# A Mamba-2 layer and a small mixture of experts on one core: VectorE's and ScalarE's work put in another order within even and odd steps

## The chip, the cores and the metric

The kernel runs on 1 core of one Trainium2 chip. The metric is the device time of one execution in microseconds (us), the median of repeated runs. Before the change it is 1826.11 us (3 runs, 1826.06 to 1827.46).

## The reference

Two sequences of 512 tokens with 512 features. First a Mamba-2 layer on the normalised input, added to the input; then a linear layer with low-rank experts (two of eight picked for each token) on the normalised sum, added again.

```python
proj = hidden_states @ in_proj_w.T                 # gate 8192, hBC 8192 + 2048, dt 128
hBC = silu(causal_conv(hBC, taps=4) + conv_b)      # hs (128 heads x 64), B, C (8 groups x 128)
dt = softplus(dt + dt_bias);  A_cs = cumsum(A * dt)            # in chunks of 128 tokens
Y_diag = (C B^T * exp(A_cs_l - A_cs_s)) @ (hs * dt)            # within a chunk
states = B^T @ (hs * dt * decay);  state[c] = state[c-1] * chunk_decay + states[c]
Y_off  = (C @ state[c-1]) * exp(A_cs)
y = (Y_diag + Y_off + D * hs) * silu(gate)
out = (y * rsqrt(mean(y^2 over a group)) * norm_weight) @ out_proj_w.T
```

Everything is float32. The large products are made of three products of rounded parts (high x high, high x low, low x high).

## The kernel before

The 8192 inner channels are 64 tiles of 128 channels (two heads of 64). A tile n has group g = n % 8. For each of the two sequences (batch rows, `for b in range(NB)`) a first phase (`bc_steps`) makes dt, the decays and the B and C matrices of the 8 groups; then `steps` runs over the tiles. A step k works on seven tiles at different stages at once, from `tq` = k+4 down to `tc` = k-2: weights loaded (tq), split and hs projected (tp = k+3), convolution and gate (ta = k+2), x times dt and the mask (tx = k+1), the states and y from them (tb = k), y's sum, gating and splitting (ty = k-1), output product (tc = k-2). A step is even or odd as tb.n is.

Each engine has a program written out by hand, in the order in which it is to work, and waits on semaphores (`done`, `wait_ge`) for what others make. Nothing plans the order: an instruction that waits holds all that follow it on its engine.

TensorE in an even step: transposes of hs of tx into bank_c (line 996), the new states of tb into bank_b (`project_input`, 1107), output product of tc into acc (1140 to 1142), product of C with the states (`project_state`, 1125, waits for the carries), gate projection of ta into bank_c (987, waits until ScalarE has read bank_c for x_dt and x_dec), hs projection of tp into bank_a (987, waits for the three taps on bank_a). An odd step begins with the masked products of two tiles (`y_diag`, 1116): that of ty into bank_b, that of tb into bank_d; then it goes on as the even one. Its `project_input` also waits for `skip` of ty, which reads bank_b.

VectorE in a step: in odd ones two times `skip` (D * hs + y from a bank, line 817); y's sum (841, y1 + y2) and its product with the gate, yg (848); tap 1 of the convolution of ta (`tap`, 759), four `carry` instructions (801, the state passed from chunk to chunk, needs ScalarE's copy of the first state), taps 2 and 3; y_lo (874); the mask of tx times C B^T in two halves (`mix`, 823); y2 (897); two scans that make the decaying mask of ta (`fall_off`, 811). Where a group ends `join_group` (696) adds the accumulated output to xacc, and between tiles 20 and 33 the layer norm of what comes next is worked in.

ScalarE: first tap with the bias (`first_tap`, 534), x times dt (eight instructions, `by_head`, 550), copy of the first state (571), x_dec (six, 550), wo_hi (584), y_hi (587), silu of the convolution, hs (597), silu of the gate, sg (600), square of yg (610, 612), rounding of the next weights, w_hi (528).

GpSimd: wlo (373, the low part of the weights of tp; waits for the hs projection before it), wo_lo (392, waits for wo_hi), sqacc (407, adds the squares). SyncE issues the transfers and is not touched.

Of the kernel before, what the change touches and what calls it, by code (L numbers as in the profile page):

```python
# [7 lines left out]
ACT = mybir.ActivationFunctionType  # L8
ALU = mybir.AluOpType
AX_X = mybir.AxisListType.X  # L10

P = 128


def preln_mamba2_moe_kernel(nc, x_d, wmain_d, wbc_d, wdt_d, par_d, bcpar_d, head_d, wo_d,
# [10 lines left out]
    NB, NT = x_d.shape[0], x_d.shape[1]  # L26
# [4 lines left out]
    NG = wbc_d.shape[0]  # L31
# [6 lines left out]
    EPS = 1e-5  # L38
    SCALING = 32.0 / RANK
    NS = NT - 1  # L40
    TAP3, BIAS, SKIP, NORMW = 3, 4, 5, 6
    assert T == 512 and HID == 512 and NG == 8 and NR == 8 and NH == P

    with ExitStack() as ctx:
# [159 lines left out]
        def done(eng, name, i, each=1, part=None):  # L204

            if i >= 0:
                eng.wait_ge(s[name], i * each + (part or each))
# [207 lines left out]
        def _(act):  # L415
            v = nc.scalar
# [42 lines left out]
            for b in range(NB):  # L459
# [71 lines left out]
                def first_tap(ta):  # L531
                    done(act, "hs_pe", ta.i)
                    hp = par[:, ta.n, :]
                    v.activation(u[:], bank_a[:], ACT.Identity, scale=hp[:, TAP3:TAP3 + 1],  # L534
                                 bias=hp[:, BIAS:BIAS + 1]).then_inc(s["u0"], 1)

                def feed_columns(t):

                    x_high(b + 1, t)
                    if b + 1 == NB and t < 2:  # L540
                        done(act, "w_lo", (b + 1) * NTILE - 1)
                        x_full(0, t)
# [11 lines left out]
                def step(tq, tp, ta, tx, tb, ty, tc):  # L554
                    if ta and ta.n >= 1:

                        done(act, "silu", ta.i - 1)
                        first_tap(ta)
                    if tx:

                        if tx.n == 0:
                            act.wait_ge(s["dt_tables"], b * 2 + 2)
                            act.wait_ge(s["dt_v"], b * 10 + 10)
                        done(act, "tr_pe", tx.i)
                        by_head(x_dt[:, tx.q], dt_tok, tx, NT).then_inc(s["x_dt_done"], 1)
                    if tb and not tx:
                        feed_columns(1)
                    if tb:

                        done(act, "state_pe", tb.i)  # L570
                        v.activation(state[:, 0, :], bank_b[:, 0:P], ACT.Copy).then_inc(s["state_first"], 1)
                    if tx:
                        if tb:
                            done(act, "state_pe", tb.i)
                        by_head(x_dec, decay, tx, NS).then_inc(s["x_dec_done"], 1)
                    if tb and not ta:
                        feed_columns(0 if tx else 2)
                    if ty and not tb:
                        feed_columns(3)
                    if ty:  # L580

                        act.wait_ge(s[f"wo_in{ty.q}"], (ty.pair + 1) * 16)
                        done(act, "out_pe", ty.i - 2)
                        v.activation(wo_split[:, ty.q, 0], woraw[:, ty.q, :], ACT.Copy).then_inc(s["wo_hi"], 1)  # L584

                        done(act, "y_gated", ty.i)
                        v.activation(y_split[:, ty.q, 0], yg[:], ACT.Copy,
                                     scale=par[:, ty.n, NORMW:NORMW + 1]).then_inc(s["y_hi"], 1)
                    if ta:

                        if ta.n < 2:

                            act.wait_ge(s["bc_g"], b * NG + (NG - 1 + ta.n))
                        else:
                            done(act, "y_skip", ta.i - 3)
                        done(act, "conv", ta.i, 3)
                        v.activation(hs[:, ta.third, :], u[:], ACT.Silu).then_inc(s["silu"], 1)  # L597

                        done(act, "gate_pe", ta.i)
                        v.activation(sg[:, ta.third, :], bank_c[:], ACT.Silu).then_inc(s["sgate"], 1)  # L600
                    if tb and not tx and b + 1 == NB:
                        act.wait_ge(s["base_in"], 16)
                        done(act, "gate_pe", tb.i)
                        v.activation(w_base_hi, w_base, ACT.Copy).then_inc(s["f_whi"], 1)
                    if ty:

                        done(act, "sq_acc", ty.i - 1)
                        if ty.g == 0:
                            done(act, "ssq_pe", ty.group - 1)
                            v.activation(sqacc[:], yg[:], ACT.Square).then_inc(s["y_sq"], 1)  # L610
                        else:
                            v.activation(sq[:], yg[:], ACT.Square).then_inc(s["y_sq"], 1)  # L612
                    if ty and not tb and b + 1 == NB:
                        x_full(0, 2)
                        x_full(0, 3)
                    if tq and tq.n >= 2:

                        round_weights(tq)
                    if tx and not tp and tx.n >= NTILE - 2 and b + 1 < NB:

                        round_bc(b + 1, tx.n - (NTILE - 2), (b + 1) * (NG // 2))
# [19 lines left out]
        def _(dve):  # L641
# [39 lines left out]
            def x_low(m, t):  # L681

                dve.wait_ge(s["ln_hi"], m * NT + (t + 1))
                if m == NB and t < 2:
                    dve.wait_ge(s["f_xt"], t + 1)
                v.tensor_tensor(xlo[:, :, t * P:(t + 1) * P], chunks(norm_bank(m, t), 0, KC),
                                xhi[:, :, t * P:(t + 1) * P].bitcast(F32), ALU.subtract).then_inc(s["ln_lo"], 1)
# [27 lines left out]
            for b in range(NB):  # L715
# [37 lines left out]
                def tap(ta, lag):  # L753
                    if lag == 1:
                        done(dve, "u0", ta.i)
                    else:
                        done(dve, "conv", ta.i, 3, lag - 1)
                    hp = par[:, ta.n, :]
                    v.scalar_tensor_tensor(out=u[:, lag:T], in0=bank_a[:, 0:T - lag],  # L759
                                           scalar=hp[:, TAP3 - lag:TAP3 - lag + 1], in1=u[:, lag:T],  # L760
                                           op0=ALU.mult, op1=ALU.add).then_inc(s["conv"], 1)
# [52 lines left out]
                def skip(tile, bank):  # L814
                    done(dve, "ydiag_pe", tile.i)
                    done(dve, "y_gated", tile.i - 2)
                    v.scalar_tensor_tensor(out=y1[:, tile.q, :], in0=hs[:, tile.third, :],  # L817
                                           scalar=par[:, tile.n, SKIP:SKIP + 1], in1=bank[:],
                                           op0=ALU.mult, op1=ALU.add).then_inc(s["y_skip"], 1)
# [6 lines left out]
                def step(tq, tp, ta, tx, tb, ty, tc):  # L826
# [8 lines left out]
                    if tb and tb.n % 2:  # L835
                        skip(ty, bank_b)
                        skip(tb, bank_d)
                    if ty:
                        done(dve, "y_off", ty.i)
                        done(dve, "y_skip", ty.i)  # L840
                        v.tensor_tensor(y1[:, ty.q, P:T], y1[:, ty.q, P:T], y2[:], ALU.add).then_inc(s["y_sum"], 1)  # L841

                        done(dve, "y_sum", ty.i)
                        done(dve, "sgate", ty.i)
                        done(dve, "y_hi", ty.i - 1)
                        done(dve, "y_sq", ty.i - 1)
                        done(dve, "y_lo", ty.i - 1)
                        v.tensor_tensor(yg[:], y1[:, ty.q, :], sg[:, ty.third, :], ALU.mult).then_inc(s["y_gated"], 1)  # L848
# [10 lines left out]
                    if tb and tb.n == 24:  # L859

                        norm_scale(b + 1)
                    if conv:
                        tap(ta, 1)
                    if tb:
                        carry(tb, 1)
                        carry(tb, 2)
                    if tb and not ta:
                        x_low(b + 1, 0 if tx else 1)
                    if conv:
                        tap(ta, 2)  # L870
                        tap(ta, 3)
                    if ty:
                        done(dve, "y_hi", ty.i)
                        v.scalar_tensor_tensor(out=y_split[:, ty.q, 1], in0=yg[:],  # L874
# [6 lines left out]
                    if ty and not tb and b + 1 == NB:  # L881
                        dve.wait_ge(s["f_whi"], 1)
                        v.tensor_tensor(w_base_lo, w_base, w_base_hi.bitcast(F32), ALU.subtract)\
                            .then_inc(s["f_wlo"], 1)
                    if tc and tc.g == NG - 1:
                        done(dve, "ssq_pe", tc.group)
                        v.tensor_scalar(ms[:], bank_d[:, 0:NT], 1.0 / (NG * P), EPS, ALU.mult, ALU.add)\
                            .then_inc(s["ms_done"], 1)
                    if tx and tx.n >= 2:
                        mix(tx, 0)  # L890
                        mix(tx, 1)
                    if tb:

                        done(dve, "yoff_pe", tb.i)
# [444 lines left out]
```

## Time and profile before

| | |
|---|---|
| median of 3 runs | 1826.11 us |
| profiled execution, its own time | 1827.73 us |
| its span | 1826.0 us |
| PE busy (matmul / weight load) | 1671.0 us (92%) / 1377.7 us (75%) |
| DVE busy | 1592.3 us (87%) |
| ACT / POOL busy | 1089.2 us (60%) / 764.0 us (42%) |
| mean granted TensorE clock | 0.97 of full speed |
| DMA | 210.92 MB, 116 GB/s |
| chain that ended last | PE 43%, DVE 42%, issue 13% |

PE is TensorE, DVE VectorE, ACT ScalarE, POOL GpSimd. Busy time counts matmuls by modelled ends, and an instruction held by another engine counts as busy, so a busy share near 100% is not an engine at its peak. The profile is one execution, 1.6 us longer than the median.

### The profile page before, as it was taken

What the parts mean: (1) busy time and instruction counts of PE and PEld (TensorE: products, weight loads), DVE (VectorE), ACT (ScalarE), POOL (GpSimd) and SP (SyncE); (2) the same over time, 40 slices, a digit from 0 to 9 for tenths busy, and PEclk for the clock granted to TensorE, in tenths of its full rate; (3) what the DMA queues carried; (4) which work ended last, traced back from release to release, by engine and by line L of the source; (5) the groups of instructions that cost most, each with busy time, mean ns of one, the idle gap of its engine ahead of it and who ended that gap; (6) DMA issues with size and microseconds to landing.
All of it is one profiled execution on the core that took longest, in us unless ns stands there. A gap on an engine that the chain in (4) does not pass through costs nothing.

```text
span 1826.0 us, 29026 instructions
## 1 busy us (share of the span) xinstructions
PE 1671.0 (92%) x9728; PEld 1377.7 (75%) x9728; DVE 1592.3 (87%) x2383; ACT 1089.2 (60%) x2975; POOL 764.0 (42%) x431
## 2 busy tenths in 40 slices
PE   8999999989999999999898999999889999999989
PEld 6877777777777777777687777777777777777867
DVE  6888999889898889898777988898889889898986
ACT  6656666655665656655466656566556656566651
POOL 3434444433444444443433444444344444444420
PEclk9999999999999999999999999999999999999999
DMA  4444334443444434433135444443334344344321
GB/s 140 126 133 127 121 118 128 111 122 106 127 114 126 127 115 124 113 121 106 40 110 141 116 124 127 121 124 115 112 111 124 110 128 128 113 126 120 104 75 47
DMA packets 101556, 210.92 MB, mean 116 GB/s; under 512 B 13600, under 2 KB 30624, under 8 KB 101280
## 3 DMA queue, kind: packets, MB, share of 16 engines
q1 hardware_dynamic: 101408, 209.06, 38.9%
q8 instruction: 79, 1.29, 0.3%
q14 instruction: 69, 0.57, 0.1%
HBM read 205.87 MB, written 3.15 MB: 114 GB/s over the span
## 4 chain that ended last, share of the span: by engine, by line
PE 43%; DVE 42%; issue 13%; ACT 1%; DVEq 1%; DMA 0%; POOL 0%; SPq 0%; ACTq 0%; POOLq 0%
PE bank_c L987 13%; PE bank_a L987 12%; DVE y L841 9%; DVE u L759 9%; DVE fall L811 8%; DVE state L801 6%; PE bank_b L1125 4%; PE bank_b L1116 4%; PE bank_d L1116 3%; DVE m_t L823 3%; PE acc L987 3%; DVE y_split L874 2%; DVE xacc L696 2%; PE bank_b L987 1%; DVE yg L848 1%
## 5 line engine op out<-in xcount | busy, mean ns | idle before, releaser
L373 POOL TENSOR_TENSOR wlo<-wraw,whi 128x1024 fp32r<-128x1024 f32 x128 | 337.2, 2634 | 122.3 <-PE bank_a L987 104.7
L407 POOL TENSOR_TENSOR sqacc<-sqacc,sq 128x512 f32<-128x512 f32 x112 | 186.0, 1661 | 481.1 <-ACT sq L612 481.1
L811 DVE TENSOR_TENSOR_SCAN fall<-fade_row,ident 128x512 f32<-128x512 f32 x256 | 341.2, 1373 | 1.0 <-POOL m_t L346 1.0
L392 POOL TENSOR_TENSOR wo_split<-woraw,wo_split 128x512 fp32r<-128x512 f32 x128 | 165.1, 1290 | 333.2 <-ACT wo_split L584 333.2
L759 DVE SCALAR_TENSOR_TENSOR u<-bank_a,par,u 128x511 f32<-128x511 f32 (+2 forms) x384 | 286.0, 745 | 12.7 <-ACT u L534 8.1
L550 ACT ACTIVATE x_dt<-bank_c,dt_tok 128x64 f32<-128x64 f32 x992 | 216.6, 333 | 102.1 <-PE bank_c L996 102.1
L1125 PE MATMUL bank_b<-c_res,state 128*128 128x128 f32 x768 | 123.3, 299 | 131.0 <-DVE state L801 131.0
L600 ACT ACTIVATE sg<-bank_c 128x512 f32<-128x512 f32 x128 | 76.9, 600 | 260.0 <-PE bank_c L987 260.0
L987 PE MATMUL bank_c<-xhi,whi 128*128 128x512 f32 x512 | 230.0, 449 | 0.0
L1125 PEld LDWEIGHTS bank_b<-c_res,state 128*128 128x128 f32 x768 | 101.9, 200 | 167.5 <-DVE state L801 166.3
L987 PE MATMUL bank_c<-xhi,wlo 128*128 128x512 f32 x512 | 215.1, 420 | 0.0
L987 PE MATMUL bank_c<-xlo,whi 128*128 128x512 f32 x512 | 215.0, 420 | 0.0
L987 PE MATMUL bank_a<-xhi,whi 128*128 128x512 f32 x544 | 213.6, 393 | 0.4 <-DVE u L759 0.4
L1140 PE MATMUL acc<-wo_split,y_split 128*128 128x512 f32 x512 | 211.4, 413 | 1.7 <-DVE y_split L874 1.7
L987 PE MATMUL bank_a<-xhi,wlo 128*128 128x512 f32 x544 | 212.0, 390 | 0.0
L987 PE MATMUL bank_a<-xlo,whi 128*128 128x512 f32 x544 | 211.8, 389 | 0.0
L1142 PE MATMUL acc<-wo_split,y_split 128*128 128x512 f32 x512 | 200.5, 392 | 0.0
L1141 PE MATMUL acc<-wo_split,y_split 128*128 128x512 f32 x512 | 199.5, 390 | 0.0
L597 ACT ACTIVATE hs<-u 128x512 f32<-128x512 f32 x128 | 81.2, 634 | 165.1 <-DVE u L759 165.1
L841 DVE TENSOR_TENSOR y<-y 128x384 f32<-128x384 f32 x128 | 176.4, 1378 | 0.1
L550 ACT ACTIVATE x_dec<-bank_c,decay 128x64 f32<-128x64 f32 x744 | 174.3, 400 | 0.0
L817 DVE SCALAR_TENSOR_TENSOR y<-hs,par,bank_b 128x512 f32<-128x512 f32 x64 | 47.8, 747 | 141.0 <-PE bank_b L1116 141.0
(253 smaller groups left out, 3489.7 us busy)
## 6 DMA issues: line engine op xcount, KB each, us to landing
wraw<-in_wmain_dram SPq DMA_DIRECT2D x128, 512.0 KB, 4.3
fade_row<-fade_scratch SPq DMA_DIRECT2D x256, 256.0 KB, 4.4
woraw<-in_wo_dram SPq DMA_DIRECT2D x128, 256.0 KB, 2.7
sdo<-exp_acs_scratch SPq DMA_DIRECT2D x256, 96.0 KB, 4.3
wraw<-in_wbc_dram SPq DMA_DIRECT2D x16, 512.0 KB, 3.5
out_dram<-xacc SPq DMA_DIRECT2D x8, 256.0 KB, 2.0
xacc<-in_x_dram SPq DMA_DIRECT2D x4, 256.0 KB, 3.9
xacc<-in_x_dram SPq DMA_DIRECT2D x1, 1024.0 KB, 8.4
```

What stands on the lines that cost most here:

```text
L373: v.tensor_tensor(wlo[:, tp.q].rearrange("p a k c -> p (a k c)"), wraw[:, tp.q, :], whi[:, tp.q].rearrange("p a k c -> p (a k c)").bitcast ...
L392: v.tensor_tensor(wo_split[:, ty.q, 1], woraw[:, ty.q, :], wo_split[:, ty.q, 0].bitcast(F32), ALU.subtract).then_inc(s["wo_lo"], 1)
L407: v.tensor_tensor(sqacc[:], sqacc[:], sq[:], ALU.add).then_inc(s["sq_acc"], 1)
L550: last = v.activation(out[:, c, ch], bank[:, c * P + i * HD:c * P + (i + 1) * HD], ACT.Copy, scale=head_column(table, tile, c, i))
L759: v.scalar_tensor_tensor(out=u[:, lag:T], in0=bank_a[:, 0:T - lag], scalar=hp[:, TAP3 - lag:TAP3 - lag + 1], in1=u[:, lag:T], op0=ALU.mult ...
L811: v.tensor_tensor_scan(fall[:, i], fade_row[:, ta.q, i], ident4[:], 0.0, ALU.mult, ALU.add)\
L841: v.tensor_tensor(y1[:, ty.q, P:T], y1[:, ty.q, P:T], y2[:], ALU.add).then_inc(s["y_sum"], 1)
L987: last = v.matmul(out, a(k), c(k), start=start and k == 0 and j == 0, stop=stop and k == KC - 1 and j == 2)
L1125: last = v.matmul(bank_b[:, c * P:(c + 1) * P], state[:, c - 1, :], c_res[:, tb.g, c * P:(c + 1) * P], start=True, stop=True)
L1140: v.matmul(acc[t][:], yhi[:, tok], wohi, start=tc.g == 0, stop=False)
L1141: v.matmul(acc[t][:], yhi[:, tok], wolo, start=False, stop=False)
L1142: last = v.matmul(acc[t][:], ylo[:, tok], wohi, start=False, stop=tc.g == NG - 1)
```

## The change

Instructions, operands and semaphores stay. On ScalarE the copy of the first state becomes a function and stands ahead of x times dt in even steps (behind it in odd ones, as before); hs's silu stands ahead of y_hi, and the gate's silu behind the square. On VectorE the taps and carries stand ahead of y's sum: in even steps tap 1, carries, taps 2 and 3; in odd steps all three taps, then the carries. `ms` and the two mixes stand ahead of y_lo. TensorE's, GpSimd's and SyncE's programs are the same.

```diff
@@ scalar @@
+                def first_state(tb):
+                    done(act, "state_pe", tb.i)
+                    v.activation(state[:, 0, :], bank_b[:, 0:P], ACT.Copy).then_inc(s["state_first"], 1)
...
+                    if tb and tb.n % 2 == 0:
+                        first_state(tb)
                     if tx:
...
                         by_head(x_dt[:, tx.q], dt_tok, tx, NT).then_inc(s["x_dt_done"], 1)
                     if tb and not tx:
                         feed_columns(1)
-                    if tb:
-                        done(act, "state_pe", tb.i)
-                        v.activation(state[:, 0, :], bank_b[:, 0:P], ACT.Copy).then_inc(s["state_first"], 1)
+                    if tb and tb.n % 2:
+                        first_state(tb)
...
-                        done(act, "y_gated", ty.i)
-                        v.activation(y_split[:, ty.q, 0], yg[:], ACT.Copy,
-                                     scale=par[:, ty.n, NORMW:NORMW + 1]).then_inc(s["y_hi"], 1)
                     if ta:
...
                         v.activation(hs[:, ta.third, :], u[:], ACT.Silu).then_inc(s["silu"], 1)
-                        done(act, "gate_pe", ta.i)
-                        v.activation(sg[:, ta.third, :], bank_c[:], ACT.Silu).then_inc(s["sgate"], 1)
+                    if ty:
+                        done(act, "y_gated", ty.i)
+                        v.activation(y_split[:, ty.q, 0], yg[:], ACT.Copy,
+                                     scale=par[:, ty.n, NORMW:NORMW + 1]).then_inc(s["y_hi"], 1)
...
                             v.activation(sq[:], yg[:], ACT.Square).then_inc(s["y_sq"], 1)
+                    if ta:
+                        done(act, "gate_pe", ta.i)
+                        v.activation(sg[:, ta.third, :], bank_c[:], ACT.Silu).then_inc(s["sgate"], 1)
@@ vector @@
                         skip(tb, bank_d)
+                    if conv:
+                        tap(ta, 1)
+                        if tb and tb.n % 2:
+                            tap(ta, 2)
+                            tap(ta, 3)
+                    if tb:
+                        carry(tb, 1)
+                        carry(tb, 2)
+                    if conv and not (tb and tb.n % 2):
+                        tap(ta, 2)
+                        tap(ta, 3)
+                    if tb and not ta:
+                        x_low(b + 1, 0 if tx else 1)
                     if ty:
                         done(dve, "y_off", ty.i)
...
-                    if conv:
-                        tap(ta, 1)
-                    if tb:
-                        carry(tb, 1)
-                        carry(tb, 2)
-                    if tb and not ta:
-                        x_low(b + 1, 0 if tx else 1)
-                    if conv:
-                        tap(ta, 2)
-                        tap(ta, 3)
+                    if tc and tc.g == NG - 1:
+                        done(dve, "ssq_pe", tc.group)
+                        v.tensor_scalar(ms[:], bank_d[:, 0:NT], 1.0 / (NG * P), EPS, ALU.mult, ALU.add)\
+                            .then_inc(s["ms_done"], 1)
+                    if tx and tx.n >= 2:
+                        mix(tx, 0)
+                        mix(tx, 1)
                     if ty:
                         done(dve, "y_hi", ty.i)
...
-                    if tc and tc.g == NG - 1:
-                        done(dve, "ssq_pe", tc.group)
...
-                    if tx and tx.n >= 2:
-                        mix(tx, 0)
-                        mix(tx, 1)
```

## Rows read from the trace of the kernel before

**Rows 1.** Waits: engine, line, releaser: us in total, times, longest us
```profile
PE bank_b L1125 <- DVE state L801: 131.0, 72, 3.6
```

**Rows 2.** Timeline of TensorE: start us, us, operation, [idle before, releaser]
```profile
114.45 0.60 PE L996 MATMUL bank_c<-ident,hs 128*128 128x128 f32 x4
...
124.69 1.09 PE L1116 MATMUL bank_b<-m_t,x_dt 128*64 128x128 f32 x16
...
531.68 1.09 PE L1116 MATMUL bank_b<-m_t,x_dt 128*64 128x128 f32 x16
...
543.71 0.60 PE L996 MATMUL bank_c<-ident,hs 128*128 128x128 f32 x4
544.14 0.83 PE L1107 MATMUL bank_b<-x_dec,b_res 128*128 128x128 f32 x6
544.73 0.48 PE L1140 MATMUL acc<-wo_split,y_split 128*128 128x512 f32 x1
...
549.78 0.49 PE L1125 MATMUL bank_b<-c_res,state 128*128 128x128 f32 x2 [2.07 <-DVE state L801]
```

**Rows 3.** Chain that ended last, gate projections in it: start us, us, what
```profile
168.10 4.34 PE bank_c L987 x12
...
194.14 2.77 PE bank_c L987 x12
...
1739.06 4.04 PE bank_c L987 x12
```

**Rows 4.** Timeline of VectorE, one early row and parts of three steps
```profile
113.03 0.53 DVE L841 TENSOR_TENSOR y<-y 128x384 f32<-128x384 f32 x1
...
500.45 1.52 DVE L759 SCALAR_TENSOR_TENSOR u<-bank_a,par,u 128x510 f32<-128x510 f32 x2
501.89 0.74 DVE L874 SCALAR_TENSOR_TENSOR y_split<-yg,par,y_split 128x512 fp32r<-128x512 f32 x1
502.56 1.29 DVE L823 TENSOR_TENSOR m_t<-fall,g_res 128x512 f32<-128x512 f32 x2
503.76 0.55 DVE L897 TENSOR_TENSOR y<-bank_b,sdo 128x384 f32<-128x384 f32 x1
504.23 2.33 DVE L811 TENSOR_TENSOR_SCAN fall<-fade_row,ident 128x512 f32<-128x512 f32 x2
...
532.83 0.75 DVE L817 SCALAR_TENSOR_TENSOR y<-hs,par,bank_b 128x512 f32<-128x512 f32 x1 [1.52 <-PE bank_b L1116]
...
541.46 3.38 DVE L811 TENSOR_TENSOR_SCAN fall<-fade_row,ident 128x512 f32<-128x512 f32 x2
544.76 2.68 DVE L841 TENSOR_TENSOR y<-y 128x384 f32<-128x384 f32 x1
...
548.09 0.74 DVE L759 SCALAR_TENSOR_TENSOR u<-bank_a,par,u 128x511 f32<-128x511 f32 x1
548.75 0.97 DVE L801 SCALAR_TENSOR_TENSOR state<-state,chunk_decay,bank_b 128x64 f32<-128x64 f32 x4
```

**Rows 5.** Timeline of GpSimd in the same stretch
```profile
505.52 2.12 POOL L407 TENSOR_TENSOR sqacc<-sqacc,sq 128x512 f32<-128x512 f32 x1 [5.03 <-ACT sq L612]
...
542.38 1.39 POOL L407 TENSOR_TENSOR sqacc<-sqacc,sq 128x512 f32<-128x512 f32 x1 [3.06 <-ACT sq L612]
543.95 3.08 POOL L373 TENSOR_TENSOR wlo<-wraw,whi 128x1024 fp32r<-128x1024 f32 x1 [0.19 <-PE bank_a L987]
548.38 1.27 POOL L392 TENSOR_TENSOR wo_split<-woraw,wo_split 128x512 fp32r<-128x512 f32 x1 [1.35 <-ACT wo_split L584]
```

**Rows 6.** Timeline of ScalarE in the even step that begins at 543.71
```profile
543.97 0.78 ACT L534 ACTIVATE u<-bank_a,par 128x512 f32<-128x512 f32 x1 [0.72 <-PE bank_a L987]
544.65 1.74 ACT L550 ACTIVATE x_dt<-bank_c,dt_tok 128x64 f32<-128x64 f32 x8
546.22 0.33 ACT L571 ACTIVATE state<-bank_b 128x128 f32<-128x128 f32 x1
546.38 1.41 ACT L550 ACTIVATE x_dec<-bank_c,decay 128x64 f32<-128x64 f32 x6
547.56 0.75 ACT L584 ACTIVATE wo_split<-woraw 128x512 fp32r<-128x512 f32 x1
```

More of the change, by code:

```diff
@@ L884, in step @@
                             .then_inc(s["f_wlo"], 1)
-                    if tc and tc.g == NG - 1:
-                        done(dve, "ssq_pe", tc.group)
-                        v.tensor_scalar(ms[:], bank_d[:, 0:NT], 1.0 / (NG * P), EPS, ALU.mult, ALU.add)\
-                            .then_inc(s["ms_done"], 1)
-                    if tx and tx.n >= 2:
-                        mix(tx, 0)
-                        mix(tx, 1)
                     if tb:
```

## The prediction

> **What bounds the kernel now.** I read the totals of waits first, then TensorE's timeline to find where in a step the waits are, then VectorE, ScalarE and GpSimd over the same microseconds. The largest wait of TensorE is the one of line 1125, the product with the states, for VectorE's carries (line 801): 131.0 us in 72 places [rows 1]. I call T the moment at which TensorE starts the transposes of an even step. One such step runs from 543.71 to the next first y product. Its transposes start at T, the new states' product at T+0.43, the output product at T+1.02, and its 12 matmuls last 2.8 us, so the states' product could start at T+3.84. It starts at 549.78, T+6.07, after 2.07 us idle [rows 2]. The even step at 114.45 was held only 0.07 us and took 10.24 us (to 124.69), so an even step without a wait takes 10.17 us. The odd step from 531.68 to 543.71 took 12.03 us and TensorE waited for nothing in it [rows 2]. Two steps without waits would be 22.2 us. From the first even step of a batch row to its last there are 29 pairs of steps: 114.45 to 844.33 and 998.74 to 1731.76, so 25.17 and 25.28 us a pair.
>
> The second cost of the same wait is the clock. After 24 of these waits the gate product behind it (12 matmuls) took 3.4 to 4.9 us and not 2.75 to 2.77; the first and the last of the 24 are shown, with one that kept its time [rows 3]. Those are matmuls at TensorE's lower level, 1.2 GHz, against 2.4 GHz. Of the 33 even steps with 2.04 to 2.12 us idle, like the one of [rows 2], 16 were followed by it; of those with 1.5 us idle none.
>
> Why VectorE is late is to be seen in its own rows. In the even step the addition that makes y's sum starts at 544.76 and takes 2.68 us, where an undisturbed one takes 0.53 [rows 4]. It ends 0.41 us after GpSimd's wlo subtraction (543.95 to 547.03) [rows 5]. Scans, products with two operands in SBUF and GpSimd's operations take turns in this way: of the pair of scans at 541.46 the second was held until sqacc (542.38 to 543.77) was over, and the pair took 3.38 us where the pair at 504.23 took 2.33. The taps, the carries, `skip` and y2 read one operand from PSUM and keep their durations beside GpSimd. So VectorE spends the 2.1 us of wlo waiting ahead of yg, a tap and the carries.
>
> **What the change does, step by step (even step).** Nothing is added or removed, and SyncE and GpSimd keep their order. VectorE runs tap 1, the carries and taps 2 and 3 first, all of which pass beside wlo. Its tap 1 can start when u is there, T+0.26+0.78, so T+1.07 [rows 6]. ScalarE copies the first state before x times dt: the new states' product ends at T+1.26, so copy from about T+1.33 to T+1.66. No row shows this wait in a full step; the nearest hand-over from TensorE to ScalarE (u at T+0.26) bounds it at 0 to 0.2 us, and 1.1 us of slack hides either. Carries from T+1.73, done T+2.70: 1.1 us before TensorE needs them at T+3.84. The stall of even steps goes. x times dt then starts at T+1.49 (it took 1.57 to the next operation), x_dec at T+3.07 and ends T+4.48 (1.41), which holds the gate product by under 0.05 us; it starts at T+4.53. Hence the next odd step starts at T+10.17 to 10.2. ScalarE's other moves cost nothing: hs needs tap 3 (T+4.15), y_hi and the square need yg (T+5.3), and only sgate, now last, needs the gate product (T+7.4), so each stands in the order in which its input comes. If one came late, the next would have 0.5 to 0.7 us of slack.
>
> What is late next? Taps 2 and 3 take 1.44 us from T+2.62 [rows 4]. Then comes, without a break, everything that takes turns with GpSimd: y's sum at T+4.06 (0.58 to yg, at 0.53 plus 0.05), yg at T+4.64 (0.61), two mixes (1.20), y_lo (0.67), then y2 (0.47, PSUM) and two scans 1.14 apart. Undisturbed, the second scan would start at T+8.73. But two GpSimd operations become ready inside it. wo_lo: ScalarE's wo_hi runs T+4.25 to T+5.00, GpSimd starts 0.07 later [rows 5, 6], during yg, and takes its 1.27 us after it. sqacc: y_hi and the square follow yg, so it is ready at about T+6.6, takes 1.39. Each costs VectorE its duration less 0.3 us (the row of 541.46: 1.05 for 1.39), 0.97 and 1.09; whichever of the two engines wins a single turn, the total stays. Second scan: T+8.73+2.06 = T+10.8. GpSimd's next wlo is released by the hs product, at T+10.17+0.15 to 0.2, T+10.35, while the first scan runs. Who gets the turn is read from two rows: GpSimd at 542.38 won against a scan due at 542.60 (0.22 later), GpSimd at 505.52 lost against one that began at 505.37. Here wlo is ahead by 0.4 us, so wlo wins. It starts when the first scan ends (T+10.8), ends 2.2 us later (547.03 against a scan that ended 544.84), T+13.0, and the second scan ends at T+14.1. VectorE's `skip` in the odd step, which could start 1.15 us after the first y product (531.68 to 532.83), T+11.3, starts at T+14.0.
>
> **Odd step.** TensorE's product into bank_b waits for that `skip`: it starts at T+14.8, not T+12.57, 2.2 us late, 2.05 of it idle. VectorE has `skip` twice, three taps (2.23) and the carries (0.97) from T+14.0: done T+18.5 (the three taps stand where y's sum, yg and tap 1 stood, 2.1 us in either order, so here the carries gain nothing), so the states' product starts at T+18.6 (TensorE's own work would allow T+18.2); with 0.64 to the gate product, 2.84 and 2.73 for the two projections the next T is at T+24.80. y_lo, now behind the mixes, is done at T+22.1, 3.7 us ahead of the output product that needs it. In this step y's sum meets wo_lo, and the first scan meets sqacc (0.6 us); the scans are done at T+25.5, 0.4 us before the next tap 1, so the next even step begins as this one did. Pair: **24.80 us**, and with 25.17 before only 0.4 won: the stall has gone from one product in the even step to another in the odd step.
>
> The odd steps in which a group of eight tiles ends hold the squares (0.8 us on TensorE, of which 0.4 fill the wait above), and their joins (1.4 us on VectorE) push the following scans by 0.74: 1.15 us for each of 7 in a row. Clock: an idle of 2.05 us is the length after which half of the waits lost it. Here it has short matmuls on both sides, so I take 0.55 of the pairs, and all 7 with the longer idle. Price: the output product at 1.2 GHz is 1.57 us longer (4.34 less 2.77), less the 0.4 of the wait behind it: 1.16. A row: 29 x 24.80 + 7 x 1.15 + 0.55 x 22 x 1.16 + 7 x 1.16 = 719.2 + 8.1 + 14.0 + 8.1 = 749.4, against 729.9 and 733.0: +36. The last even step of each row loses its stall and slow gate, -3.7 each: -7. The steps with the layer norm's small operations: +2 each row. Sum **+33**. The profiled execution took 1827.73 us (span 1826.0), 1.6 over the median of 1826.11; I add to the median: **1859 us**.
>
> The Trainium skill, page "SBUF — State Buffer", section "Who interferes with whom", says that VectorE with two SBUF inputs and a GpSimd operation that reads SBUF exclude each other for the whole instruction, and that issue order decides. It speaks against this change, since the order in which VectorE meets GpSimd is all that it alters. Read per instruction the trace agrees (the second of two scans at 541.46 lost its turn) and the pair is 24.80 us; if two scans back to back kept the turn, the pair would be the 22.65 us of the first rival.
>
> **Rivals.** (1) The second scan wins over wlo in the even step. It decides at 0.2 us or less between wlo's start and the scan's: my chain of ten VectorE durations has to be 0.2 us too long, or the gate product 0.2 us later. Then the scans end at T+11.95, `skip` at T+12.6, in time, and with it the carries of the odd step at T+16.4; 6.21 us behind that (0.64, 2.84, 2.73) the next T is at T+22.65. Row: 29 x 22.65 + 7 x 0.45 = 660 (0.45 is the squares' 0.8 less a wait of 0.35), so 143 us less for both rows, no clock loss: 1680 us. For it: the margin is small against such a chain. Against: the durations repeat within 0.02 us all through the trace. (2) wlo wins, but the clock is kept in the odd step's wait, since the work before it is another: 44 us less than the forecast, 1815 us. For it: 17 of 33 kept it. Against: they had 12 long matmuls straight before. With every pair losing it, the time is 1882. (3) The change does not move the wait: the copy of the first state or u is what holds the carries, within 0.2% of before. Against: u is there at T+1.04 and the carries now start at T+5.04 [rows 4, 6].
>
> **How the numbers follow.** Forecast 0.62 (own range 1835 to 1885); rival 2 0.18, of which 0.11 faster and 0.05 the same; rival 1 0.17; rival 3 0.01; the rest 0.02 slower. Within 0.2% is what a measurement of this kernel can't tell from no change (1822.5 to 1829.8). Faster 0.28, same 0.06, slower 0.66. The range 1806 to 1892 leaves out rival 1 and a little at both ends.
>
> **What would show it.** Right: no wait of line 1125 for line 801 in even steps; y's sum at 0.53 to 0.55 in them; in even steps a pair of scans of some 4.5 us; waits of line 1107 for `skip` (line of y1) of 2 us in 60 odd steps; output products of 4.3 us in half of them. Wrong: scans of 2.33 us in even steps with wlo 3.3 us long behind them (rival 1), or a pair of steps of 24.8 us with output products of 2.8 us (rival 2).

## The result and the profile after

The changed kernel takes 1881.32 us (median, 1880.72 to 1882.13), beside 1826.09 us for the kernel before; the ratio is 1.0305, 95% interval 1.0287 to 1.0323. It is 3% slower. The profiled execution took 1880.72 us with a span of 1879.0 us, against 1827.73 and 1826.0, and the mean granted clock is 0.963 of full speed, against 0.97.

From the first even step of a batch row to the last, 29 pairs of steps, the two rows now take 760.7 and 763.7 us, where they took 729.9 and 733.0: 61.5 us more. The two last even steps, 14.0 us each before, take 10.2: 7.6 less. All that lies outside these stretches adds up to 0.9 less, so the profiled executions differ by 53.0 us (the medians by 55.2). In line numbers of the new file `skip` is 824, y's sum 861, yg 868, the scans 818, the new states' product 1117, the states' product 1135.

The totals of waits (engine, line, releaser: us in total, times, longest us), to set against [rows 1]:

```profile
PE bank_b L1117 <- DVE y L824: 139.3, 60, 2.9
...
PE bank_b L1135 <- DVE state L808: 17.0, 10, 2.7
```

The 131.0 us for the carries have become 17.0, and a wait of 139.3 us has appeared in the odd steps, for `skip`. The groups of lines (busy us, mean ns of one, idle before) show where VectorE has its time now:

```profile
L818 DVE TENSOR_TENSOR_SCAN fall<-fade_row,ident 128x512 f32<-128x512 f32 x256 | 466.1, 1859 | 1.0 <-POOL m_t L346 1.0
...
L830 DVE TENSOR_TENSOR m_t<-fall,g_res 128x512 f32<-128x512 f32 x248 | 259.3, 1086 | 0.0
...
L861 DVE TENSOR_TENSOR y<-y 128x384 f32<-128x384 f32 x128 | 110.0, 859 | 0.1
```

In the kernel before these were

```profile
L811 DVE TENSOR_TENSOR_SCAN fall<-fade_row,ident 128x512 f32<-128x512 f32 x256 | 341.2, 1373 | 1.0 <-POOL m_t L346 1.0
...
L841 DVE TENSOR_TENSOR y<-y 128x384 f32<-128x384 f32 x128 | 176.4, 1378 | 0.1
L823 DVE TENSOR_TENSOR m_t<-fall,g_res 128x512 f32<-128x512 f32 x248 | 163.5, 700 | 0.0
```

So 66 us of held time left y's sum, 125 came to the scans and 96 to the mixes, with the same operations. One even step, T = 505.44, on VectorE (start us, us, operation), which answers to [rows 4]:

```profile
509.51 0.55 DVE L861 TENSOR_TENSOR y<-y 128x384 f32<-128x384 f32 x1
510.09 0.69 DVE L868 TENSOR_TENSOR yg<-y,sg 128x512 f32<-128x512 f32 x1
510.70 3.50 DVE L830 TENSOR_TENSOR m_t<-fall,g_res 128x512 f32<-128x512 f32 x2
514.12 0.74 DVE L891 SCALAR_TENSOR_TENSOR y_split<-yg,par,y_split 128x512 fp32r<-128x512 f32 x1
514.78 0.55 DVE L907 TENSOR_TENSOR y<-bank_b,sdo 128x384 f32<-128x384 f32 x1
515.25 4.44 DVE L818 TENSOR_TENSOR_SCAN fall<-fade_row,ident 128x512 f32<-128x512 f32 x2
519.61 0.72 DVE L824 SCALAR_TENSOR_TENSOR y<-hs,par,bank_b 128x512 f32<-128x512 f32 x1
```

and GpSimd in the same step (compare [rows 5]):

```profile
510.49 1.46 POOL L392 TENSOR_TENSOR wo_split<-woraw,wo_split 128x512 fp32r<-128x512 f32 x1 [2.42 <-ACT wo_split L589]
512.14 1.50 POOL L407 TENSOR_TENSOR sqacc<-sqacc,sq 128x512 f32<-128x512 f32 x1 [0.20 <-ACT sq L615]
515.77 2.83 POOL L373 TENSOR_TENSOR wlo<-wraw,whi 128x1024 fp32r<-128x1024 f32 x1 [2.13 <-PE bank_a L997]
```

y's sum is undisturbed (0.55). The pair of mixes takes 3.50 us instead of 1.28, held by wo_lo and by sqacc. The scans start at T+9.81; wlo starts at T+10.33, takes the turn at the end of the first scan and holds the second until its own end at 518.60: 4.44 us for the pair, and `skip` comes at T+14.17. TensorE in the odd step behind it (compare [rows 2]):

```profile
515.62 1.09 PE L1126 MATMUL bank_b<-m_t,x_dt 128*64 128x128 f32 x16
...
517.52 0.66 PE L1006 MATMUL bank_c<-ident,hs 128*128 128x128 f32 x4
...
520.47 0.91 PE L1117 MATMUL bank_b<-x_dec,b_res 128*128 128x128 f32 x6 [2.30 <-DVE y L824]
```

The even step takes 10.18 us without any wait; the odd one 14.80 where the clock holds, and 16.1 where it does not (the one shown ends a group of tiles and takes 15.40). The clock is in the windows of busy time (stretch, its length, busy us of each engine with counts, granted clock, DMA), of the output products of the odd steps at 515.62 and 567.88:

```profile
520.40:524.50 4.10, 4.03 (x24) 3.57 (x24) 3.99 (x9) 2.55 (x9) 0.98 (x1) 1.00 0.84 159
...
575.00:578.00 3.00, 3.00 (x11) 2.33 (x11) 2.93 (x7) 1.21 (x3) 1.28 (x1) 0.68 0.83 274
```

The 0.68 is a mean over the stretch; from 574 to 576 it is 0.50, the lower of TensorE's two levels (1.2 GHz against 2.4). Of 58 odd steps 37 have the slow output product (matmuls 0.43 us apart and not 0.23), all behind the wait for `skip`; the slow gate products of even steps [rows 3], 24 before, are gone.

### The profile page after: what moved, and what is told of

Same layout as the page of the kernel before. It is cut to its first block, busy times and chain, and to the rows that moved or that the text cites. A ratio compares the mean times of both kernels' runs of the same rounds, so it can differ in the third digit from the quotient of the medians.

```text
span 1879.0 us, 29026 instructions
## 1 busy us (share of the span) xinstructions
PE 1690.6 (90%) x9728; PEld 1398.3 (74%) x9728; DVE 1736.0 (92%) x2383; ACT 1097.2 (58%) x2975; POOL 773.7 (41%) x431
## 4 chain that ended last, share of the span: by engine, by line
DVE 37%; PE 37%; issue 23%; ACT 3%; DVEq 0%; DMA 0%; POOL 0%; SPq 0%; ACTq 0%; POOLq 0%
PE bank_a L997 8%; DVE fall L818 8%; PE bank_c L997 7%; DVE u L766 5%; DVE state L808 4%; DVE m_t L830 4%; PE acc L1150 3%; DVE yg L868 3%; PE acc L1151 3%; PE acc L1152 3%; DVE y L861 3%; DVE y L824 3%; PE acc L997 3%; PE bank_b L1117 3%; DVE y L907 2%
## 5 line engine op out<-in xcount | busy, mean ns | idle before, releaser
L818 DVE TENSOR_TENSOR_SCAN fall<-fade_row,ident 128x512 f32<-128x512 f32 x256 | 466.1, 1859 | 1.0 <-POOL m_t L346 1.0
L830 DVE TENSOR_TENSOR m_t<-fall,g_res 128x512 f32<-128x512 f32 x248 | 259.3, 1086 | 0.0
L1117 PE MATMUL bank_b<-x_dec,b_res 128*128 128x128 f32 x768 | 119.2, 295 | 139.3 <-DVE y L824 139.3
L1150 PE MATMUL acc<-wo_split,y_split 128*128 128x512 f32 x512 | 234.5, 458 | 5.8 <-DVE y_split L891 5.8
L1151 PE MATMUL acc<-wo_split,y_split 128*128 128x512 f32 x512 | 220.2, 430 | 0.0
L1152 PE MATMUL acc<-wo_split,y_split 128*128 128x512 f32 x512 | 218.1, 426 | 0.0
L1117 PEld LDWEIGHTS bank_b<-x_dec,b_res 128*128 128x128 f32 x768 | 102.0, 202 | 152.5 <-issue 152.5
L997 PE MATMUL bank_c<-xhi,whi 128*128 128x512 f32 x512 | 213.0, 416 | 0.0
L997 PE MATMUL bank_c<-xhi,wlo 128*128 128x512 f32 x512 | 200.5, 392 | 0.0
L997 PE MATMUL bank_c<-xlo,whi 128*128 128x512 f32 x512 | 200.0, 391 | 0.0
L534 ACT ACTIVATE u<-bank_a,par 128x512 f32<-128x512 f32 x128 | 99.6, 778 | 151.0 <-PE bank_a L997 150.9
L602 ACT ACTIVATE y_split<-yg,par 128x512 fp32r<-128x512 f32 x128 | 92.9, 726 | 151.4 <-DVE yg L868 151.2
```

What stands on the lines that cost most here:

```text
L818: v.tensor_tensor_scan(fall[:, i], fade_row[:, ta.q, i], ident4[:], 0.0, ALU.mult, ALU.add)\
L830: v.tensor_tensor(m_t[:, ta.q, i], chunks(fall[:, i]), g_res[:, ta.g], ALU.mult)\
L997: last = v.matmul(out, a(k), c(k), start=start and k == 0 and j == 0, stop=stop and k == KC - 1 and j == 2)
L1117: last = v.matmul(bank_b[:, c * P:(c + 1) * P], b_res[:, tb.g, c, :], x_dec[:, c, :], start=True, stop=True)
L1150: v.matmul(acc[t][:], yhi[:, tok], wohi, start=tc.g == 0, stop=False)
L1151: v.matmul(acc[t][:], yhi[:, tok], wolo, start=False, stop=False)
```

## The experiments

**wlo behind the scans.** The changed kernel, with a wait on GpSimd.

```diff
                     if tp and tp.n >= 2:
                         done(pool, "hs_pe", tp.i - 1)
+                        if tx:
+                            done(pool, "fall_done", tx.i, 2)
                         split_weights(tp)
```

> The changed kernel with one wait more on GpSimd: wlo of a step waits until the two scans of the step before are done. No work is added. If the loss of the change is the second scan's lost turn (theory: wlo starts 0.4 us ahead of it, the scan is held 2.2 us, skip and the new states' product come late, and TensorE's clock falls behind that wait), the second scan ends at T+12.0, the odd step's product into bank_b starts about on time, and a pair of steps takes 22.65 us, not 24.97 (undisturbed clock) or 26.3 (slow clock): about 1680 us, at most 1710. If the loss lies with VectorE's order as such (rival: y's sum, yg and y_lo come too late for others, whatever GpSimd does), or if the later wlo is itself late for the hs projection, the time stays at 1860 us or more.

Measured: 1711.35 us, ratio to before 0.9368 (0.9351 to 0.9384). A pair takes 22.84 us (10.17 and 12.67), and no output or gate product in the pairs has the slow clock. VectorE, and GpSimd below it, in an even step with T = 554.96:

```profile
564.76 2.32 DVE L820 TENSOR_TENSOR_SCAN fall<-fade_row,ident 128x512 f32<-128x512 f32 x2
567.01 0.71 DVE L826 SCALAR_TENSOR_TENSOR y<-hs,par,bank_b 128x512 f32<-128x512 f32 x1
...
561.66 1.50 POOL L409 TENSOR_TENSOR sqacc<-sqacc,sq 128x512 f32<-128x512 f32 x1 [0.20 <-ACT sq L617]
567.22 2.39 POOL L373 TENSOR_TENSOR wlo<-wraw,whi 128x1024 fp32r<-128x1024 f32 x1 [4.06 <-DVE fall L820]
```

The scans start at T+9.80 as in the changed kernel and last 2.32 us and not 4.44. wlo starts 1.9 us later than it could and nobody misses it. So the 170 us between this and the changed kernel are the one lost turn and what hangs on it. The time is 1 us above the range I gave; the odd step is 12.67 us and not 12.48 (22.65 less 10.17).

**VectorE's part alone** (ScalarE as before).

> VectorE's part of the change alone, ScalarE in its order of before. The first state is then copied behind x times dt, ready at T+2.84, 1.15 us later. By the theory of turns the carries still are ready (T+3.9) when TensorE wants them (T+3.84), but all that follows on VectorE is 1.15 us later, against GpSimd's operations that stay in place: wo_lo then passes beside taps, but wlo (T+10.35) starts ahead of or within the first scan: skip at about T+14.8 and a pair of 25.6 us or more, so 1900 us or more, slower than the whole change. Rival: ScalarE's new order is what makes the change slow; then this is faster than 1881, near or below 1826.

Measured: 1776.4 us, ratio 0.9722 (0.9706 to 0.9738). This expectation fell: the half of the change that I thought harmful by itself is a gain. The scans of the even step with T = 555.94, and GpSimd:

```profile
565.30 3.37 DVE L811 TENSOR_TENSOR_SCAN fall<-fade_row,ident 128x512 f32<-128x512 f32 x2
568.60 0.71 DVE L817 SCALAR_TENSOR_TENSOR y<-hs,par,bank_b 128x512 f32<-128x512 f32 x1
...
565.41 2.18 POOL L407 TENSOR_TENSOR sqacc<-sqacc,sq 128x512 f32<-128x512 f32 x1 [3.50 <-ACT sq L612]
567.54 3.30 POOL L373 TENSOR_TENSOR wlo<-wraw,whi 128x1024 fp32r<-128x1024 f32 x1
```

I had left sqacc at T+6.6, its place in the whole change. With ScalarE's order of before the square stands behind the gate's silu, so sqacc comes at T+9.5, in the first scan. It holds the second by 1.05 us, but wlo must stand behind it in GpSimd's own queue, and when sqacc ends the scan is first. The scans take 3.37 us, `skip` is at T+12.66 and a pair takes 23.45 us; so it is in 48 of 60 even steps. In the other 12 sqacc takes the first scan's turn and wlo the second's (pairs of 5.1 to 5.3 us), and there 11 odd steps, not 37, have the slow clock. sqacc is a shield: 1.05 us paid, 2.1 us (4.44 less 2.33) avoided.

**ScalarE's part alone** (VectorE as before).

> ScalarE's part alone, VectorE in its order of before. In even steps the carries stand behind y's sum, yg and tap 1, so an earlier first state gives nothing, and x_dec ends 0.4 us later, still ahead of the gate product. By the theory of turns 1826 us within 0.5%. Rival (ScalarE's order makes the change slow): 1850 us or more.

Measured: 2013.3 us, ratio 1.1018 (1.1001 to 1.1034). This expectation fell too. The rival was right that ScalarE's order can harm; the reason I had not seen is in the waits:

```profile
DVE y_split L881 <- ACT y_split L602: 171.3, 127, 2.0
```

The change puts y_hi behind hs's silu, which waits for tap 3. In VectorE's old order y_lo, right behind tap 3, needs y_hi: 1.37 us of nothing in nearly every step. With VectorE's new order y_lo stands behind the mixes and this wait does not show. The two halves belong together in this point.

**ScalarE's part, y_hi kept.** The early first state and the early square only; the diff is against ScalarE's part.

```diff
                     if ty:
...
                         v.activation(wo_split[:, ty.q, 0], woraw[:, ty.q, :], ACT.Copy).then_inc(s["wo_hi"], 1)
+                        done(act, "y_gated", ty.i)
+                        v.activation(y_split[:, ty.q, 0], yg[:], ACT.Copy,
+                                     scale=par[:, ty.n, NORMW:NORMW + 1]).then_inc(s["y_hi"], 1)
                     if ta:
...
                         v.activation(hs[:, ta.third, :], u[:], ACT.Silu).then_inc(s["silu"], 1)
-                    if ty:
-                        done(act, "y_gated", ty.i)
-                        v.activation(y_split[:, ty.q, 0], yg[:], ACT.Copy,
-                                     scale=par[:, ty.n, NORMW:NORMW + 1]).then_inc(s["y_hi"], 1)
```

> ScalarE's part of the change without its middle edit: y_hi stays ahead of hs's silu; the early first state and the early square are in; VectorE as before. ScalarE's part alone took 2013 us, and in its trace VectorE's y_lo waits 1.37 us for y_hi in every step, since y_hi stands behind a silu that needs tap 3. If that edit is the cause, this is within 30 us of before, 1800 to 1855. If the early square (wlo finds GpSimd idle) is what costs 187 us, it stays above 1950.

Measured: 1819.88 us, ratio 0.9964 (0.9953 to 0.9974). So y_hi's place costs 193 us in VectorE's old order (2013.3 less 1819.9), and the early first state and the early square win 6 to 7 there.

**The square put back** behind the gate's silu, all else as in the change.

```diff
+                    if ta:
+                        done(act, "gate_pe", ta.i)
+                        v.activation(sg[:, ta.third, :], bank_c[:], ACT.Silu).then_inc(s["sgate"], 1)
                     if ty:
                         done(act, "sq_acc", ty.i - 1)
...
                             v.activation(sq[:], yg[:], ACT.Square).then_inc(s["y_sq"], 1)
-                    if ta:
-                        done(act, "gate_pe", ta.i)
-                        v.activation(sg[:, ta.third, :], bank_c[:], ACT.Silu).then_inc(s["sgate"], 1)
```

> The changed kernel with one pair of ScalarE instructions put back: the gate's silu stands ahead of the square again, so the square waits for the gate product. By the theory of turns it is the early square that costs: with it sqacc is over before the scans, GpSimd stands idle when the hs projection ends, and its wlo takes the turn of the second scan. With the square behind, sqacc (ready at T+8.8) falls into the first scan and holds the second by 1.05 us, wlo is queued behind sqacc and comes after the scan: scans done at T+12.1 instead of T+14.1, a pair of 22.9 to 23.3 us and no lost clock, 1700 to 1745 us. If VectorE's order alone decides (rival), 1870 us or more as before.

Measured: 1807.53 us, ratio 0.9899 (0.9884 to 0.9914): better than the changed kernel by 74 us, so the square's place matters, but far from 1745. VectorE's scans in two even steps, T = 563.40 and 588.46, and GpSimd in them:

```profile
572.39 5.36 DVE L818 TENSOR_TENSOR_SCAN fall<-fade_row,ident 128x512 f32<-128x512 f32 x2
...
597.16 3.37 DVE L818 TENSOR_TENSOR_SCAN fall<-fade_row,ident 128x512 f32<-128x512 f32 x2
...
572.14 1.30 POOL L407 TENSOR_TENSOR sqacc<-sqacc,sq 128x512 f32<-128x512 f32 x1 [1.96 <-ACT sq L619]
573.71 2.96 POOL L373 TENSOR_TENSOR wlo<-wraw,whi 128x1024 fp32r<-128x1024 f32 x1 [0.27 <-PE bank_a L997]
...
597.21 2.25 POOL L407 TENSOR_TENSOR sqacc<-sqacc,sq 128x512 f32<-128x512 f32 x1 [2.24 <-ACT sq L619]
599.41 3.29 POOL L373 TENSOR_TENSOR wlo<-wraw,whi 128x1024 fp32r<-128x1024 f32 x1
```

Where sqacc starts 0.25 us ahead of the first scan it takes that scan's turn, and wlo then takes the second's: 5.36 us. Where it starts 0.05 us behind, the scan is first, sqacc shields the second, 3.37 us. Of 60 even steps 25 are of the good kind and 35 have pairs of 5.1 to 5.5 us, with 35 waits for `skip` and 21 slow output products. My expectation had sqacc ready at T+8.8, within the first scan; it starts at T+8.74 and T+8.75 in the two kinds, and the scan at T+8.99 and T+8.70. The turns went as supposed; which kind a step is hangs on 0.3 us in the start of the scan, and a forecast that took one kind for all steps could not hold. This kernel is VectorE's part alone (1776.4 us) with the early first state and y_hi's new place, and it is 31 us slower. What a ScalarE edit is worth hangs on what else is moved; no run parts these two.

**Both cures.**

> Both cures: the square behind the gate's silu, and wlo behind the scans. By the theory of turns they take away the same thing, so the second adds nothing: within 15 us of the run with the square alone (1700 to 1745). If they act on different waits, it is 30 us or more below the better of the two (1711).

Measured: 1711.71 us, ratio 0.9375 (0.9361 to 0.9389). The wait alone gave 1711.35: where wlo is kept behind the scans, the square's place is worth nothing. Against the square alone it is 96 us less, because that cure works in only 25 of 60 steps; my bound of 15 us rested on its working in all, and fell with it.

**The change with the first state's copy left late** (behind x times dt).

```diff
-                    if tb and tb.n % 2 == 0:
-                        first_state(tb)
                     if tx:
...
-                    if tb and tb.n % 2:
+                    if tb:
                         first_state(tb)
```

> The whole change except that the first state's copy stays behind x times dt. VectorE's part alone (1776 us) and the whole (1881) differ by three ScalarE edits; this takes the first of them out. If the early square and y_hi behind silu make the difference, as square_last says for the square, this stays with the whole change: 1850 to 1900. If the early first state is what brings VectorE's second scan under wlo, it falls to 1776 or so.

Measured: 1899.63 us, ratio 1.0401 (1.0377 to 1.0425), at the upper end of the expected range. So the early first state is not what brings the second scan under wlo; inside the change it helps by 18 us. (y_hi's new place was not tried alone inside the change.) Without the early copy the carries end at T+3.86 and not T+2.71, both scans of the even step lose a turn (pairs of 5.1 us in 48 of 60 even steps), and `skip`, at T+14.37, is 0.2 us later than in the change:

```profile
PE bank_b L1115 <- DVE y L822: 140.1, 60, 2.7
```

**The wait filled.** Eight matmuls more per odd step.

```diff
                         if tx.n >= 2:
                             done(pe, "sgate", tx.i)
+                        if tb and tb.n % 2:
+                            for k in range(8):
+                                v.matmul(tr_bank(tx)[:], whi[:, tb.q, 0, k % KC, :], xhi[:, k % KC, :],
+                                         start=True, stop=True)
                         transposes(hs[:, tx.third, :], tr_bank(tx)).then_inc(s["tr_pe"], 1)
```

> The changed kernel with eight matmuls of 512 columns more in each odd step, ahead of the transposes, into a bank that the transposes overwrite: about 1.85 us of work that TensorE does in the time in which it would wait for skip (2.2 to 2.3 us). It tests the clock. If the slow output products of the odd steps come from the idle time ahead of them, they are all at 2.8 us now, the pairs are the 24.97 us of those that kept the clock, and the time falls by 1.3 us for each slow one, to 1835 to 1850 us although work was added. If the clock falls for another reason, the time stays at 1881 or rises by up to 1.85 us a pair (to 1990).

Measured: 1851.56 us, ratio 1.0134 (1.0119 to 1.0149), 29.8 us less than the changed kernel with 496 matmuls more, and 1.6 above the expected range. The idle time ahead of the new states' product is down from 2.3 us to 0.4 in most odd steps. No output product of an odd step is slow, where 37 were (one of an even step is), and a pair without a group's end takes 24.98 us. The two stretches are 740.3 and 746.1 us, 38 us less than in the changed kernel, where 36 x 1.3 would be 47; outside them the kernel is 9 us longer. Where these two times 9 us are stays open. The idle time is the cause of the slow clock, and the clock is worth some 38 us of the changed kernel's time. (The kernel before had 24 slow products of its own, so this is not 38 of the 55 us lost.)

**The kernel before, wlo behind yg.**

```diff
                         done(pool, "hs_pe", tp.i - 1)
+                        if ty:
+                            done(pool, "y_gated", ty.i)
                         split_weights(tp)
```

> The kernel before the change, its orders on VectorE and ScalarE untouched, with one wait more on GpSimd: wlo waits until yg of the same step is done. If the stall of the kernel before is only y's sum losing its turn to wlo, then y's sum starts at T+1.05 and takes 0.55 us, the carries are done at T+3.9 instead of T+6.0, wlo runs beside the taps and carries, and a pair takes 22.3 to 22.6 us with no lost clock: 1655 to 1690 us, as good as or better than any reordering. If the order of taps and carries is what counts (rival), the carries still come late by the time of y's sum and yg, and the time stays at 1780 us or more.

Measured: 1696.21 us, ratio 0.929 (0.9274 to 0.9305). VectorE in the even step with T = 551.34, and GpSimd:

```profile
552.54 0.53 DVE L843 TENSOR_TENSOR y<-y 128x384 f32<-128x384 f32 x1
553.10 0.69 DVE L850 TENSOR_TENSOR yg<-y,sg 128x512 f32<-128x512 f32 x1
...
554.37 0.97 DVE L803 SCALAR_TENSOR_TENSOR state<-state,chunk_decay,bank_b 128x64 f32<-128x64 f32 x4
...
553.92 2.40 POOL L373 TENSOR_TENSOR wlo<-wraw,whi 128x1024 fp32r<-128x1024 f32 x1 [2.39 <-DVE yg L850]
```

y's sum starts at T+1.20, the carries end at T+4.00, wlo lies beside taps and carries and is not held. A pair takes 22.4 us (10.42 and 12.00). The stall that the change was aimed at is cured here, but for a few tenths of a us, without moving a single instruction of VectorE or ScalarE: it was y's sum losing a turn, not its place. The time is 6 us above the range.

**The same with an early first state, and the carries ahead of tap 1.**

```diff
+                    if tb and tb.n % 2 == 0:
+                        first_state(tb)                  # ScalarE, ahead of x times dt
...
-                    if conv:
-                        tap(ta, 1)
                     if tb:
                         carry(tb, 1)
                         carry(tb, 2)
...
                     if conv:
+                        tap(ta, 1)
                         tap(ta, 2)
```

> The kernel before with wlo behind yg (1696 us), and of the change only what brings the carries forward without moving y's sum: the first state's copy ahead of x times dt in even steps, and the carries ahead of tap 1. In the 1696 us kernel the states' product still waits 0.2 us in even steps and 0.9 us in the 14 that follow the end of a group. If those waits are the carries' place alone, they go: 50 x 0.2 + 14 x 0.7 = 20 us, 1676 us. If VectorE is by now the bound (its rows follow each other with no idle time over a whole pair of steps), little or nothing is won: 1690 to 1697.

Measured: **1682.13 us**, ratio 0.9211 (0.9193 to 0.9229), the fastest of the study: 14 us below the last. The even step is down to 10.18 us and the odd one up to 12.1 to 12.2: of the 20 us that the first reading promised 14 were won. In the odd steps the copy still stands behind x times dt, and the carries, now ahead of tap 1, wait 0.36 us for it; apart from that VectorE's rows follow each other without a gap over the pair, as the second reading said. The run has two edits, the early copy and the place of the carries; what each is worth was not parted.

## Why the prediction was right, and where it was off

The time (1881.32) lies in the range and the direction was right; it is 22 us above the forecast, 4 below the top of its own range of 1835 to 1885. It is near the 1882 that rival 2 gives for a slow clock in every pair, but by chance: 21 of 58 pairs kept the clock. By its steps:

- The stall of even steps goes: shown. The even step is 10.18 us (forecast 10.17) in all but the steps with the layer norm.
- The second scan loses its turn to wlo: shown, by the pair of 4.44 us (forecast 4.5) and by the run with wlo behind the scans. Scans at T+9.81 for T+9.63, wlo at T+10.33 for T+10.35, `skip` at T+14.17 for T+14.0. Whether 0.4 us would decide was the main risk. wlo won in all 58 even steps in which it ran (the last of each row has none, and its scans take 2.33 us): against the second scan in 54, against the first in 4 of the layer norm's steps.
- The wait moves to the odd step: 60 waits, 139.3 us. The odd step is 14.80 us, forecast 14.63: `skip` is 0.15 us later than the sum said. Over 58 pairs this term of 24.80 us, measured 24.97, is 10 us.
- The clock: 38 slow products forecast (0.55 of 22, and 7, for two rows), 37 measured, at 1.30 us each and not 1.16: 4 us. That the count came out within one is in part luck. The 0.55 was read from 33 waits of 2.04 to 2.12 us in the kernel before, of which the 22 up to 2.08 us lost the clock 16 times and the 11 from 2.10 us never, so their length alone did not decide. Rival 2 (clock kept) is out, and the filled wait shows that the idle time is what loses it.
- The layer norm's steps: forecast +2 us a row. Ten even steps of that region took 10.5 to 12.1 us where 10.2 is the rule: 6 to 8 us a row, mostly from states' products that again wait for the carries. This was the worst-sized term, 10 us in all.
- Group ends: the odd step is 0.6 us longer with the clock kept and 0.9 with it lost, and not 0.41; the next `skip` is 0.13 to 0.57 us later and not 0.74. Together 1.0 us for each and not 1.15: 1 us a row.
- "ScalarE's other moves cost nothing" was wrong. The sum itself had sqacc at T+6.6 (measured T+6.70) because the square was early, but I did not ask what followed if it were not. The runs show 74 us for the square's place, and that y_hi's move costs 193 us where VectorE's moves do not cover it. The forecast did not suffer, since it was for the whole change.
- Rival 1 (the scan wins) was a true alternative of this program: the run with the wait comes close to that case, 1711 us where I had worked out 1680.

## What to carry to other kernels

When two engines shut each other out, the place of an instruction is worth less than who stands beside it: look in the timeline for operations whose duration is the other engine's end plus a constant, and put work that the other does not hold (here VectorE's taps and carries, with an operand in PSUM) beside the other's long operation. A wait on the engine that has slack (GpSimd, 42% busy) gave 130 us; the new order on VectorE (87% busy) gave 50 by itself and, with ScalarE's, lost 55. Before moving an instruction ahead, ask also what its result sets free elsewhere: an earlier square freed GpSimd at the wrong moment.

## What the runs showed of the hardware

- Turns between VectorE's operations on two SBUF operands (scans, y's sum, yg, mixes, y_lo) and GpSimd's subtractions and additions are given in order of arrival, one instruction at a time. sqacc 0.25 us ahead of a scan took its turn, 0.05 us behind it did not. Over the twelve traces GpSimd's operation started 0.06 to 0.45 us ahead of one of VectorE's 1132 times, and VectorE's was held each time; it started 0.01 to 0.45 us behind 1131 times, and VectorE's was held once. VectorE's held operation ends 0.41 us (a 0.53 us sum) to 1.08 us (a scan) after GpSimd's end; a wlo that is held ends 2.2 us after VectorE's, 0.2 less than its own duration.
- An operation in GpSimd's queue can protect VectorE: sqacc, 1.3 us long, kept a wlo of 2.4 us away.
- VectorE's taps, with one operand in PSUM, are not held: all 384 take 0.72 to 0.75 us in the kernel before and in the changed one, beside wlo or not.
- In the changed kernel TensorE fell to its lower level behind idle times of 2.28 to 2.33 us in 19 of 38 odd steps, and behind 2.4 to 2.9 us in 18 of 20. With the time filled it held the higher level in the output products of all 58.
